# Fetching nine table tiles with SyncE from pair 17 on, and cutting the last group's gathers to the rows it owns, in a graph message-passing kernel

## The chip, the cores and the metric

The kernel runs on one core of one Trainium2 chip. The metric is the device time of one execution in microseconds, as the median of several runs. PE is TensorE, DVE is VectorE, ACT is ScalarE, POOL is GpSimd and SP is SyncE.

## The reference

There are 6,250 nodes with 128 float32 features, and 106,250 edges sorted by destination node, each with a source, a destination, 64 attributes and a weight. What is computed is

```python
ef  = relu(edge_attr @ We1 + be1) @ We2 + be2
ef  = ef * sigmoid(edge_weight[:, None] @ Wt + bt)
msg = relu(concat([x[src], ef]) @ Wn1 + bn1) @ Wn2 + bn2
out = segment_sum(msg, dst, 6250) + x
out = layernorm(x + out)
```

## The kernel before

**Table.** `x @ Wn1[:128] + bn1` is computed once for all nodes, in 13 blocks, and written to a table in DRAM (`node_table`). The first half of the message layer is then a gather of table rows by source node.

**Groups and pairs.** A group is 512 edges, in four tiles of 128. Two groups make a pair, and there are 104 pairs, numbered 0 to 103, in 104 steps and a few more at the end. The last 2,048 edges of the input come first (pairs 0 and 1), and the others follow from edge 0 on. Since 106,250 is no multiple of 2,048, the last group of all (of pair 103) holds 266 edges of its own and 246 that the first group has already. Before the change the first group's copy of them is left out: DVE writes -1 over their destinations (`L1051`, 246 numbers in one partition), so that they match no node of the group's window.

**A step.** In step s, PE transposes the attributes of pair s (`L822`), adds up the messages of pair s-3 by one-hot matmuls (`L804`), multiplies the weighted edge features of pair s-2 (`L845`), and then runs the first layer of pair s (`L858`) and the second layer of pair s-1 (`L870`). Ahead of `L858` it waits for six of the eight gathers of pair s-2. ACT copies sums, applies relu to pair s-3 (`L590`), copies the transposed attributes of pair s (`L624`), makes the sigmoid weights (`L647`) and applies the first relu (`L655`). DVE makes one-hots, counts and sums, and adds the gathered rows to the product of pair s-2 (`pre`, `L1124`), which is the signal `pre_ready`. Every eight or nine pairs, a block of 512 nodes is complete and is normalised and stored between these.

**Gathers.** POOL has one indirect DMA for each tile of 128 rows (`L518`). The first 32 read `x` itself, for pairs 0 to 3, since the table is not there yet. From pair 4 on they read the table, eight for a pair, into a ring of four pairs. Ahead of pair p, POOL waits for `pre` of pair p-4 (p from 8 on), and from pair 20 on (`CLOSE_FROM`) for `pre` of pair p-2.

**Fetched tiles.** In some pairs (`FETCHED`: 13, 25, ..., 97, eight of them) POOL leaves out the eighth tile. SP fetches it row by row instead. In each of its rounds n, `fetch_rows` loads 11 row numbers into registers (`L485`) and issues 11 DMAs of one row each (`L490`), so that 12 rounds fill a tile. SP's round n also loads the attributes `ea` of pair n (`L424`), once PE has transposed those of pair n-4, and its weights `ew` (`L430`), once ACT has made the sigmoids of pair n-4:

```python
            for n in range(BODY, PAIRS):
                sp.wait_ge(eaT_ps, n - BODY + 1)
                load_edges(n)
                sp.wait_ge(tw_ready, n - BODY + 1)
                load_weights_of(n)
                if n == BODY:
                    sp.wait_ge(src_in, 48)
                fetch_rows(n)
```

The rows of the tile of pair p are fetched in rounds p-9 to p+2. In step p, ACT waits for all 128 of them (`rows_in`), and for `pre` of pair p-4, and copies them to the ring (`place_rows`, `L586`). Its own queue is in order, so that everything behind, `L624` of pair p first, comes after this copy.

**The end.** In the steps after the last pair, DVE adds up what is left, `pre` of the last group is made tile by tile, as each of its four gathers lands (`pre_tile`), and PE adds them up in `sum_last`. The last block of nodes is normalised and stored.

Of the kernel before, what the change touches and what calls it, by code (L numbers as in the profile page):

```python
# [79 lines left out]
FETCH_ROWS, FETCH_STEPS = 11, 12  # L80
FETCHED = list(range(13, 98, FETCH_STEPS))


def gnn_kernel(nc, x, src, dst, edge_attr, edge_weight, We1, be1, We2, be2, Wt, bt, Wn1, bn1, Wn2, bn2, out):
# [11 lines left out]
    STEPS = PAIRS + SUPER_LAG - 1  # L96
    ROWS = [P, G - P]
# [14 lines left out]
    with ExitStack() as ctx:  # L112
# [35 lines left out]
        dst_e = sb("dst_e", [P, G, TILES])  # L148
        dst_more = sb("dst_more", [P, TILES])
# [72 lines left out]
        src_cast, dst_cast, dst_moved = sem("src_cast"), sem("dst_cast"), sem("dst_moved")  # L222
        dst_shifted = sem("dst_shifted")
# [185 lines left out]
        def _(sp):  # L409
# [64 lines left out]
            def fetch_rows(n):  # L474

                f, at = divmod(n - (FETCHED[0] - FETCH_STEPS + 3), FETCH_STEPS)
                if not 0 <= f < len(FETCHED) or at * FETCH_ROWS >= P:
                    return
                if f == 0 and at == 0:
                    wait_table(sp)  # L480
                if at == 0 and f > 1:
                    sp.wait_ge(placed, f - 1)
                g = FETCHED[f] * PAIR + PAIR - 1
                parts = range(at * FETCH_ROWS, min((at + 1) * FETCH_ROWS, P))
                rows = nc.values_load_multi_w_load_instructions(  # L485
                    src_rows[g % P:g % P + 1, g // P, :].rearrange("a (p j) -> a j p", j=TILES)
                    [:, ORDER[TILES - 1], parts.start:parts.stop], engines=(SP_ENGINE,), min_val=0, max_val=N - 1,
                    skip_runtime_bounds_check_because="the edge's source node, which the inputs bound")[1]
                for part, row in zip(parts, rows):
                    sp.dma_start(fetched[part:part + 1, f % 2, :], table[bass.ds(row, 1), :])\  # L490
                        .then_inc(rows_in[f % 2], 16)

            for n in range(BODY, PAIRS):
                sp.wait_ge(eaT_ps, n - BODY + 1)
                load_edges(n)
                sp.wait_ge(tw_ready, n - BODY + 1)
                load_weights_of(n)
                if n == BODY:
                    sp.wait_ge(src_in, 48)
                fetch_rows(n)  # L500
            sp.wait_ge(last.y_done, 1)
# [4 lines left out]
        def _(pool):  # L506
# [8 lines left out]
            pool.memset(zero_c[:, :], 0.0).then_inc(zero_ready, 1)  # L515

# [9 lines left out]
            wait_table(pool)  # L526
            for p in range(RAW // PAIR, PAIRS):
# [6 lines left out]
                for q in range(PAIR):  # L534
                    for t in range(TILES):
# [4 lines left out]
                        else:  # L540
                            landed = last_gather_in[0 if q == 0 else 1 + t]
                        gather_rows(gathered[:, p % BODY * PAIR + q, t * C:(t + 1) * C], table,
                                    src_e[:, p * PAIR + q, t:t + 1], landed,
# [4 lines left out]
        def _(act):  # L548
# [56 lines left out]
            def step(i, k):  # L605
# [14 lines left out]
                if s in FETCHED:  # L620
                    place_rows(s)
# [89 lines left out]
        def _(pe):  # L711
# [95 lines left out]
            def step(i, k):  # L807
# [19 lines left out]
                if raw and k == 0:  # L827
                    pe.wait_ge(dst_moved, 2)
                    pe.wait_ge(table_ready, len(JOBS) - 1)
                    for r in range(2):  # L830
                        transpose_ids(1, r)
# [143 lines left out]
        def _(dve):  # L975
# [53 lines left out]
            def ids_part(b):  # L1029
# [15 lines left out]
                if b == 14:  # L1045
# [4 lines left out]
                    dve.wait_ge(dst_shifted, 2)  # L1050
                    nc.vector.memset(ids_f[0:1, 1, 0, 0:SHARED], -1.0).then_inc(dst_moved, 2)  # L1051
# [114 lines left out]
            def step(i, k):  # L1166
# [28 lines left out]
                if isinstance(i, int) and s == PAIRS:  # L1195
                    dve.wait_ge(sum_ps, PAIRS - 2)
                    for q in range(PAIR):
# [7 lines left out]
                if isinstance(i, int) and s == 0:  # L1205
# [3 lines left out]
                    add_raw_bias(0)  # L1209
                if live(i, k, MSG_LAG):  # L1210
# [54 lines left out]
            def pre_tile(at, t):  # L1265
                of = slice(t * C, (t + 1) * C)
                dve.wait_ge(last_gather_in[1 + t], 16)
                make_pre(h[:, at, of], psM[:, 1, of], gathered[:, at, of]).then_inc(last_pre, 1)

# [184 lines left out]
```

## Time and profile before

| | |
|---|---|
| runs, us | 1058.53, 1058.31, 1056.51 |
| median, us | 1058.31 |
| profiled execution, us | 1060.79 |
| its span, us | 1059.0 |
| mean granted clock of TensorE | 0.932 of full speed |
| busy share of the span | PE 82%, POOL 74%, DVE 61%, ACT 56% |
| DMA, mean | 140 GB/s |

The profiled execution took 1060.79 us, of which the span shown is 1059.0 us. Times in the rows are from the start of that span. In a timeline, a row has its start, its duration, the engine, the line, the operation, and in brackets how long the engine had been idle and what released it. The register and branch instructions of an engine are not counted as busy, and a DMA instruction of POOL is: its bar is the time in which POOL writes the descriptors, not the transfer.

### The profile page before, as it was taken

Reading aid. Unit: us, or ns where it says so; the run is one execution under the profiler, and the core shown is the slowest. Engines: PE = TensorE matmul, PEld = TensorE weight load, DVE = VectorE, ACT = ScalarE, POOL = GpSimd, SP = SyncE. Lnnn points to the kernel's source line nnn. Section 1 sums busy time; section 2 is a strip of 40 time slices with the busy share of each in tenths; the row PEclk is TensorE's granted clock in tenths of the full one; section 3 lists DMA queues with packets and bytes.
Section 4 is the critical chain, followed back from the end, with each engine's and each line's share of the span. In section 5 each row is a group of like instructions: output and inputs, shape, how many; then the busy total and the mean of one; then the engine's idle time right before and its main releaser. Section 6 shows DMA issues by size and latency. Waiting matters only on the chain.

```text
span 1059.0 us, 18862 instructions
## 1 busy us (share of the span) xinstructions
PE 865.2 (82%) x5031; PEld 636.0 (60%) x5032; DVE 649.5 (61%) x1688; ACT 590.3 (56%) x657; POOL 782.3 (74%) x833
## 2 busy tenths in 40 slices
PE   6999959988877788787787887888788787787884
PEld 6667636666655566555666665656666565564663
DVE  4767736766664664674556655656556566557566
ACT  5576626665565565564554654655555554555542
POOL 7777777577777777777777777777777777777773
PEclk9999969999999989999898998998899999999897
DMA  8944454445444444454444445444434445444221
GB/s 240 296 147 141 143 172 145 129 152 173 136 132 143 123 143 143 123 153 136 128 128 151 143 120 150 133 134 143 139 118 152 125 133 153 126 141 144 82 52 52
DMA packets 80573, 148.66 MB, mean 140 GB/s; under 512 B 20071, under 2 KB 48934, under 8 KB 80454
## 3 DMA queue, kind: packets, MB, share of 16 engines
q1 hardware_dynamic: 51494, 89.79, 25.5%
q0 software_dynamic: 26368, 54.05, 20.1%
q10 hardware_dynamic: 2592, 3.48, 0.9%
q8 instruction: 45, 0.74, 0.3%
q14 instruction: 74, 0.61, 0.2%
HBM read 140.85 MB, written 6.40 MB: 139 GB/s over the span
## 4 chain that ended last, share of the span: by engine, by line
POOL 45%; issue 21%; PE 15%; DMA 8%; DVE 7%; SPq 2%; ACT 2%; DVEq 1%; ACTq 0%; POOLq 0%
POOL gathered L518 45%; DMA gathered<-node_table,src_e 6%; PE psS L804 4%; PE psM L845 3%; PE psE L870 3%; DVE h L1124 2%; PE psH L858 2%; DMA x_sb<-in_x 1%; SPq L490 1%; ACT h L590 1%; DVE onehot L1130 1%; SPq L485 1%; PE psT L822 1%; ACT tw L647 0%; PE psS L789 0%
## 5 line engine op out<-in xcount | busy, mean ns | idle before, releaser
L518 POOL DMA_INDIRECT gathered<-node_table,src_e x792 | 750.4, 947 | 250.7 <-issue 234.4
L804 PE MATMUL psS<-onehot,h 128*128 128x128 f32 x1656 | 241.7, 306 | 94.7 <-ACT h L590 93.1
L655 ACT ACTIVATE h<-psH,be_c 128x1024 f32<-128x1024 f32 x104 | 115.8, 1113 | 317.4 <-PE psH L858 317.2
L804 PEld LDWEIGHTS psS<-onehot,h 128*128 128x128 f32 x1656 | 223.5, 216 | 112.9 <-issue 58.9
L1124 DVE TENSOR_TENSOR h<-psM,gathered 128x1024 f32<-128x1024 f32 (+1 forms) x104 | 122.8, 1182 | 248.6 <-DMA gathered<-node_table,src_e 211.0
L647 ACT ACTIVATE tw<-ew,bt_c,wt_c 128x1024 f32<-128x1024 f32 x104 | 235.3, 2263 | 14.8 <-DVE efw L1145 14.5
L845 PE MATMUL psM<-wn,efw 128*128 128x128 f32 x1664 | 214.7, 285 | 4.8 <-DVE h L1124 4.8
L870 PE MATMUL psE<-h,we 128*128 128x512 f32 x416 | 212.3, 634 | 0.0
L845 PEld LDWEIGHTS psM<-wn,efw 128*128 128x128 f32 x1664 | 207.9, 203 | 5.6 <-DVE h L1124 5.6
L1145 DVE SCALAR_TENSOR_TENSOR efw<-psE,be_c,tw 128x1024 f32<-128x1024 f32 x104 | 133.2, 1280 | 102.6 <-PE psE L870 101.7
L1130 DVE TENSOR_SCALAR onehot<-split_ids,dst_e 128x65 f32<-128x65 f32 x832 | 174.0, 272 | 0.0
L870 PEld LDWEIGHTS psE<-h,we 128*128 128x128 f32 x416 | 72.7, 195 | 131.6 <-issue 131.6
L858 PE MATMUL psH<-eaT,we 64*128 64x512 f32 x416 | 120.5, 656 | 33.9 <-DMA gathered<-node_table,src_e 20.8
L590 ACT ACTIVATE h<-h 128x1024 f32<-128x1024 f32 (+1 forms) x108 | 110.6, 1026 | 65.1 <-DVE h L1124 64.6
L1138 DVE TENSOR_REDUCE found<-onehot 128x128 f32<-128x512 f32 x104 | 109.8, 1055 | 3.6
L822 PEld LDWEIGHTS psT<-ident,ea 128*128 128x128 f32 x416 | 52.5, 142 | 54.1 <-issue 54.1
L1088 DVE TENSOR_TENSOR acc<-acc,found 128x128 f32 x204 | 58.1, 285 | 21.3 <-issue 17.2
L624 ACT ACTIVATE eaT<-psT 128x512 f32<-128x512 f32 x104 | 61.3, 589 | 12.9 <-PE psT L822 10.4
L822 PE MATMUL psT<-ident,ea 128*128 128x128 f32 x416 | 62.9, 274 | 0.0
L858 PEld LDWEIGHTS psH<-eaT,we 64*128 64x128 f32 x416 | 32.0, 188 | 48.4 <-DMA gathered<-node_table,src_e 26.5
L789 PE MATMUL psS<-wn,staged_own 128*128 128x128 f32 x88 | 21.4, 329 | 36.7 <-ACT h L590 36.7
L789 PEld LDWEIGHTS psS<-wn,staged_own 128*128 128x128 f32 x88 | 15.3, 218 | 41.5 <-issue 41.5
(112 smaller groups left out, 340.6 us busy)
## 6 DMA issues: line engine op xcount, KB each, us to landing
ew<-in_edge_weight SPq DMA_DIRECT2D x104, 512.0 KB
ea<-in_edge_attr SPq DMA_DIRECT2D x104, 256.0 KB, 2.9
fetched<-node_table SPq DMA_DIRECT2D x1024, 0.5 KB
gathered<-node_table,src_e POOLq DMA_INDIRECT x792, 2.5
x_sb<-in_x SPq DMA_DIRECT2D x6, 512.0 KB, 9.4
out_y<-x_sb ACTq DMA_DIRECT2D x12, 256.0 KB
node_table<-gathered SPq DMA_DIRECT2D x7, 256.0 KB, 5.4
node_table<-h SPq DMA_DIRECT2D x4, 256.0 KB, 3.8
```

What stands on the lines that cost most here:

```text
L518: pool.indirect_dma_start(to, None, rows, bass.IndirectOffsetOnAxis(index, 0)).then_inc(landed, by)
L590: return nc.scalar.activation(at, at, ACT.Relu)
L647: nc.scalar.activation(tw[:, s % 2, :].rearrange("c (o i m) -> c o i m", o=2, i=2), ew[s // 2 % 2][:, s % 2 * PAIR:(s % 2 + 1) * PAIR, :] ...
L655: nc.scalar.activation(h1[:, s % 2, :], psH[:, :, :].rearrange("p r e -> p (r e)"), ACT.Relu, bias=be1_c[:, :]).then_inc(h1_ready, 1)
L804: return nc.tensor.matmul(to, h[:, (k - SUM_LAG) % BODY * PAIR + q, t * C:(t + 1) * C], hot, start=(t == 0), stop=(t == TILES - 1))
L822: mm = nc.tensor.transpose(psT[:, (a * PAIR + q) * P:(a * PAIR + q + 1) * P], ea[k // 2][:, k % 2 * PAIR + q, a * P:(a + 1) * P], ident[:, :])
L845: mm = nc.tensor.matmul(psM[:, q, t * P:(t + 1) * P], efw[:, (k - MSG_LAG) % 2, of], wn1[:, 1, :], start=True, stop=True)
L858: mm = nc.tensor.matmul(psH[:, a, :], we1[a * F:(a + 1) * F, :], eaT[a * F:(a + 1) * F, k % 2, :], start=True, stop=True)
L870: mm = nc.tensor.matmul(psE[:, r, :], we2[:, :], h1[:, (k - EF_LAG) % 2, r * GE:(r + 1) * GE], start=True, stop=True)
L1124: return nc.vector.tensor_tensor(to, of, rows, ALU.add)
L1130: made = nc.vector.tensor_scalar(onehot[:, (k - MSG_LAG) % 2, q * TILES + t, :].rearrange("p (a b) -> p a b", b=IDS), split_ids[:, :, 0:ID ...
L1145: nc.vector.scalar_tensor_tensor(efw[:, (k - EF_LAG) % 2, :], psE[:, :, :].rearrange("p r e -> p (r e)"), be2_c[:, :], tw[:, (k - EF_LAG) ...
```

## The change

It has two parts.

1. *Fetched tiles.* SP fetches 13 rows in a round instead of 11, so that 10 rounds fill a tile (nine of 13 rows, one of 11), and `FETCHED` becomes 17, 27, ..., 97, which are nine pairs. The rows of pair p are fetched in rounds p-6 to p+3. ACT copies them in step p+1 instead of p. In SP's round the fetch comes between the load of `ea` and the wait for the load of `ew`.
2. *Shared edges.* The first group keeps its 246 shared edges, and the last group leaves them out. POOL makes `own_edges`, 128 x 4 numbers that are N for an own edge and -1 for a shared one, ahead of its first gather, and DVE takes the minimum of it and the last group's destinations in step 0. DVE's write of -1 (`L1051`) goes, and PE waits for the shifted destinations only. The last four gathers fetch 67, 66, 67 and 66 rows instead of 128.

```diff
-FETCH_ROWS, FETCH_STEPS = 11, 12
-FETCHED = list(range(13, 98, FETCH_STEPS))
+FETCH_ROWS, FETCH_STEPS = 13, 10
+FETCHED = list(range(17, 98, FETCH_STEPS))
...
+    LAST_EDGES = GE - SHARED
...
+        own_edges = sb("own_edges", [P, TILES])
...
             def fetch_rows(n):
-                f, at = divmod(n - (FETCHED[0] - FETCH_STEPS + 3), FETCH_STEPS)
+                f, at = divmod(n - (FETCHED[0] - FETCH_STEPS + 4), FETCH_STEPS)
...
             for n in range(BODY, PAIRS):
                 sp.wait_ge(eaT_ps, n - BODY + 1)
                 load_edges(n)
-                sp.wait_ge(tw_ready, n - BODY + 1)
-                load_weights_of(n)
                 if n == BODY:
                     sp.wait_ge(src_in, 48)
                 fetch_rows(n)
+                sp.wait_ge(tw_ready, n - BODY + 1)
+                load_weights_of(n)
...
             pool.memset(zero_c[:, :], 0.0).then_inc(zero_ready, 1)
+            pool.memset(own_edges[:, :], float(N)).then_inc(own_step, 1)
+            pool.wait_ge(own_step, 1)
+            pool.affine_select(out=own_edges[:, :], in_=own_edges[:, :], compare_op=ALU.is_gt, fill=-1.0,
+                               base=LAST_EDGES, pattern=[[-1, TILES]], channel_multiplier=-TILES).then_inc(own_ready, 1)
...
+            def last_rows(t):
+                return -(-(LAST_EDGES - ORDER[t]) // TILES)
...
-                        gather_rows(gathered[:, p % BODY * PAIR + q, t * C:(t + 1) * C], table,
-                                    src_e[:, p * PAIR + q, t:t + 1], landed,
+                        rows = last_rows(t) if p * PAIR + q == G - 1 else P
+                        gather_rows(gathered[0:rows, p % BODY * PAIR + q, t * C:(t + 1) * C], table,
+                                    src_e[0:rows, p * PAIR + q, t:t + 1], landed,
...
-                if s in FETCHED:
-                    place_rows(s)
+                if s - 1 in FETCHED:
+                    place_rows(s - 1)
...
                 if raw and k == 0:
-                    pe.wait_ge(dst_moved, 2)
+                    pe.wait_ge(dst_shifted, 2)
...
                         move_ids(r)
-                    dve.wait_ge(dst_shifted, 2)
-                    nc.vector.memset(ids_f[0:1, 1, 0, 0:SHARED], -1.0).then_inc(dst_moved, 2)
...
                 if isinstance(i, int) and s == PAIRS:
                     dve.wait_ge(sum_ps, PAIRS - 2)
+                    dve.wait_ge(dst_kept, 1)
...
                     add_raw_bias(0)
+                    keep_own_edges()
...
+            def keep_own_edges():
+                last_dst = dst_of(G - 1).rearrange("p (b a) -> p b a", a=2)
+                dve.wait_ge(dst_e_ready, 2)
+                dve.wait_ge(own_ready, 1)
+                nc.vector.tensor_tensor(last_dst, last_dst, own_edges[:, :].rearrange("p (a b) -> p b a", a=2), ALU.min)\
+                    .then_inc(dst_kept, 1)
```

**SP's queue at a fetching round.** Before, the end of one round of 11 rows and the begin of the next (a DMA of a row has a register instruction, `ISA`, ahead of it):

```order
L490 DMA fetched<-node_table 1x128
L424 DMA ea<-in_edge_attr 128x2x256 [waits eaT_ps]
L430 DMA ew<-in_edge_weight 128x1024 [waits tw_ready]
L485 TENSOR_LOAD src_rows
L490 ISA
L490 DMA fetched<-node_table 1x128
```

The same place after the change:

```order
L493 DMA fetched<-node_table 1x128
L433 DMA ew<-in_edge_weight 128x1024 [waits tw_ready]
L427 DMA ea<-in_edge_attr 128x2x256 [waits eaT_ps]
L488 TENSOR_LOAD src_rows
L493 ISA
L493 DMA fetched<-node_table 1x128
```

The load of `ew` with its wait now stands behind the round's rows, and the load of `ea` and the rows stand together.

**POOL's queue, its begin and its gathers.** Before (the gathers of one form that stand together are one row):

```order
L515 MEMSET zero_c 128x1
L518 DMA h<-in_x,raw_e 128x128 x16
L518 DMA raw_own<-in_x,raw_e 128x128 x16
L518 DMA gathered<-node_table,src_e 128x128 x792
L112 UNCONDITIONAL_BRANCH
```

After:

```order
L518 MEMSET zero_c 128x1
L519 MEMSET own_edges 128x4
L521 AFFINE_SELECT own_edges<-own_edges 128x4
L525 DMA h<-in_x,raw_e 128x128 x16
L525 DMA raw_own<-in_x,raw_e 128x128 x16
L525 DMA gathered<-node_table,src_e 128x128 x787
L525 DMA gathered<-node_table,src_e 67x128
L525 DMA gathered<-node_table,src_e 66x128
L525 DMA gathered<-node_table,src_e 67x128
L525 DMA gathered<-node_table,src_e 66x128
```

Two small instructions are new ahead of the first gather. There are 791 gathers from the table instead of 792, and the last four are the short ones.

**DVE's queue, from the shifted destinations to step 0.** Before:

```order
L1048 CAST span_i<-span_f 80x2
L993 TENSOR_SCALAR h<-h,span_f 80x512
L1051 MEMSET h 1x246
L998 TENSOR_TENSOR h<-psM,bn_all 128x512
L998 TENSOR_TENSOR h<-psE,bn_all 128x512
L982 COPY dst_e<-psM 128x4x128
L982 COPY dst_e<-psM 128x4x80
L998 TENSOR_TENSOR raw_own<-psS,bn_all 128x512
L1145 SCALAR_TENSOR_TENSOR efw<-psE,be_c,tw 128x1024
```

After:

```order
L1060 CAST span_i<-span_f 80x2
L1005 TENSOR_SCALAR h<-h,span_f 80x512
L1010 TENSOR_TENSOR h<-psM,bn_all 128x512
L1010 TENSOR_TENSOR h<-psE,bn_all 128x512
L994 COPY dst_e<-psM 128x4x128
L994 COPY dst_e<-psM 128x4x80
L1010 TENSOR_TENSOR raw_own<-psS,bn_all 128x512
L1287 TENSOR_TENSOR dst_e<-dst_e,own_edges 128x4
L1155 SCALAR_TENSOR_TENSOR efw<-psE,be_c,tw 128x1024
```

The write of -1 is gone, and the minimum is new behind the bias of step 0.

## Rows read from the trace of the kernel before

**Rows 1.** The page: the chain that ended last, by engine.
```profile
POOL 45%; issue 21%; PE 15%; DMA 8%; DVE 7%; SPq 2%; ACT 2%; DVEq 1%; ACTq 0%; POOLq 0%
```

**Rows 2.** The gathers by tile: minimum, median and maximum ns, first and last start.
```profile
L518 POOL DMA_INDIRECT gathered<-node_table,src_e x792: 938/944/1436, 43.8 to 1043.6; - x198
```

**Rows 3.** POOL's timeline where it waited longest.
```profile
84.96 0.94 POOL L518 DMA_INDIRECT gathered<-node_table,src_e  x1 [1.52 <-DVE h L1124]
...
211.37 0.94 POOL L518 DMA_INDIRECT gathered<-node_table,src_e  x1 [8.01 <-DVE h L1124]
...
221.67 0.94 POOL L518 DMA_INDIRECT gathered<-node_table,src_e  x1 [0.62 <-issue]
```

**Rows 4.** Busy time by stretch: PE, PEld, DVE, ACT, POOL; then clock, DMA share, GB/s.
```profile
211.37:1023.05 811.68, 667.11 (x3800) 488.35 (x3800) 490.24 (x1293) 456.71 (x500) 613.84 (x648) 0.93 0.46 135
```

**Rows 5.** ACT's timeline at the first fetched tile (pair 13).
```profile
146.65 0.31 ACT L586 ACTIVATE gathered<-fetched 128x128 f32<-128x128 f32 x1 [16.02 <-DMA fetched<-node_table]
```

**Rows 6.** PE's timeline: transposes of pair 7; first layer of pairs 13, 14, 20.
```profile
85.73 0.60 PE L822 MATMUL psT<-ident,ea 128*128 128x128 f32 x4
...
147.58 2.08 PE L858 MATMUL psH<-eaT,we 64*128 64x512 f32 x4 [12.66 <-ACT eaT L624]
157.71 1.13 PE L858 MATMUL psH<-eaT,we 64*128 64x512 f32 x4
164.94 1.13 PE L858 MATMUL psH<-eaT,we 64*128 64x512 f32 x4
...
207.70 1.13 PE L858 MATMUL psH<-eaT,we 64*128 64x512 f32 x4
```

**Rows 7.** SP's timeline: one round of 11 rows, and a slow load of ew.
```profile
79.67 1.70 SPq L430 DMA_DIRECT2D ew<-in_edge_weight  x1
...
123.34 0.41 SPq L424 DMA_DIRECT2D ea<-in_edge_attr  x1
123.81 0.47 SPq L430 DMA_DIRECT2D ew<-in_edge_weight  x1
127.02 4.44 SPq L490 DMA_DIRECT2D fetched<-node_table  x11
131.51 0.41 SPq L424 DMA_DIRECT2D ea<-in_edge_attr  x1
```

**Rows 8.** The chain: the last row of the first fetched tile.
```profile
145.45 1.17 DMA fetched<-node_table
```

**Rows 9.** SP's waits: us in total, times, longest.
```profile
SPq L430 <- ACT tw L647: 149.4, 73, 4.9
```

**Rows 10.** The chain after the last gather of pair 101.
```profile
1023.05 2.47 DMA gathered<-node_table,src_e
...
1046.93 0.91 PE psM L804 x8
```

**Rows 11.** Timeline of the last two gathers, and DVE's adds that wait for them.
```profile
1042.27 0.98 POOL L518 DMA_INDIRECT gathered<-node_table,src_e  x1 [0.30 <-issue]
...
1043.55 0.96 POOL L518 DMA_INDIRECT gathered<-node_table,src_e  x1 [0.30 <-issue]
...
1045.80 0.64 DVE L1124 TENSOR_TENSOR h<-psM,gathered 128x128 f32<-128x128 f32 x2
```

**Rows 12.** Timeline of POOL ahead of its first gather, and of DVE at L1051 and behind.
```profile
1.20 0.28 POOL L509 TENSOR_SCALAR_AFFINE_SELECT ident<-ident 128x128 f32<-128x128 f32 x1 [0.24 <-POOL ident L507]
...
3.23 1.10 POOL L518 DMA_INDIRECT h<-in_x,raw_e  x1 [1.31 <-DMA raw_e<-in_src]
...
35.68 0.26 DVE L1051 MEMSET h<- 1x246 f32 x1 [0.17 <-DVE h L993]
35.87 0.62 DVE L998 TENSOR_TENSOR h<-psM,bn_all 128x512 f32<-128x512 f32 x1
...
44.54 1.28 DVE L1145 SCALAR_TENSOR_TENSOR efw<-psE,be_c,tw 128x1024 f32<-128x1024 f32 x1 [3.87 <-PE psE L870]
```

**Rows 13.** The page: POOL's DMA queue: packets, MB, share of 16 engines.
```profile
q0 software_dynamic: 26368, 54.05, 20.1%
```

More of the change, by code:

```diff
@@ L221, in gnn_kernel @@
             sem(n) for n in ("raw_xT_ps", "raw_xT_ready", "raw_ps", "raw_ready"))
-        src_cast, dst_cast, dst_moved = sem("src_cast"), sem("dst_cast"), sem("dst_moved")
-        dst_shifted = sem("dst_shifted")
+        own_ready, own_step = sem("own_ready"), sem("own_step")
+        src_cast, dst_cast = sem("src_cast"), sem("dst_cast")
+        dst_shifted, dst_kept = sem("dst_shifted"), sem("dst_kept")
         src_ps, dst_ps, src_e_ready, dst_e_ready = (
```

## The prediction

> **What bounds the kernel now.** I read the chain of waits first. POOL has 45% of it and "issue" 21% [rows 1], which is for the most part the gap between two gathers. The gathers, taken by tile, last 944 ns each [rows 2], and with 0.30 us between two. From the first gather of pair 20 to the last of pair 101 POOL starts 648 more in 811.7 us [rows 4], 1.2526 us each: it hardly rests there. PE, with the larger busy share, waits for it. So the time is POOL's time up to pair 101, plus what follows. POOL rests at three places only [rows 3]: ahead of pair 8 (1.52 us, of which 0.30 are the usual gap), ahead of pair 20 (8.01) and ahead of pair 21 (0.62). That is 1.22 + 7.71 + 0.32 us of real waiting.
>
> Where do the 7.71 us come from? POOL waits for DVE's pre of pair 18. Going back in time, ACT stands still for 16.02 us ahead of the copy of the fetched tile of pair 13 [rows 5], and PE with it for 12.66 us [rows 6]. The tile's last row was issued at 145.45 [rows 8]. SP had begun it in its first round, and its rounds took longer than compute's steps of 7.2 us [rows 6], for one round costs 8.17 us (123.34 to 131.51 [rows 7]). After the copy compute runs at its own pace, and has not caught up when POOL comes to pair 20.
>
> **The change part by part.**
>
> *One gather less.* Eight pairs leave out a tile before, nine after: -1.25 us. Up to pair 20 both leave out one (pair 13, pair 17), so POOL would come to pair 20 at the same time, 211.37 - 7.71 = 203.66.
>
> *The first fetch.* It begins in round 11, which needs the transposes of pair 7, done at 86.3 [rows 6]. The price of a round: 8.17 us for 11 rows, of which 4.44 are the DMAs and 127.02 - 124.28 = 2.74 the loads of row numbers [rows 7], so 0.65 us for each row more and 9.47 us for 13 rows. Every third block of rows took 0.35 us more. Nine rounds are 85.2 + 1.05 us. In the tenth, 3.2 us pass before the first row (3.68 less the load of ew, which now stands behind), 4.2 to the last one's issue, and 1.2 until ACT goes on [rows 5, 8]. With compute 0.3 us earlier (below), the copy can start at 86.0 + 85.2 + 1.05 + 8.6 = 180.9. ACT would be ready for it at about 168 (POOL starts the last gather of pair 15 at 84.7 + 63 x 1.248 = 163.3, it lands 2.5 us later [rows 10], and DVE's add and ACT's relu take 1.2 and 1.1), so **ACT still waits some 12 us**, now later. What matters is what follows: first layer of pair 18 0.93 us after the copy, of pair 19 10.13 and of pair 20 another 7.23 later, as it went at pair 13 [rows 5, 6]: 199.2. Before, POOL started 3.67 us after the first layer of pair 20 (207.70 and 211.37). Now it could at 202.9, and it comes there at 203.7: no wait. A slow issue of ew costs 1.24 us (1.70 instead of 0.46 [rows 7]), and two of eleven such rounds had one. I take a wait of 0.4 us for these. Between 0 and 2.5 all is possible. That is **-7.3 us**, and -0.3 for the wait ahead of pair 21, which has the same cause.
>
> *The later fetches.* Ten rounds cost 9 x 9.47 + 8.17 + 1.05 = 94.5 us, while POOL needs 79 x 1.2526 = 99.0 us for ten pairs. SP is behind by some 12 us and makes up 4.5 in each period: ACT waits about 7 us at pair 27, 3 at pair 37, and for nothing later. At pair 27 the copy comes at 180.5 (the ea of round 21) + 86.3 + 8.6 = 275.4, the first layer of pair 30 at 293.7 and POOL could go on at 297.4. It gets there at 302.7: 5.3 us to spare. If a finished block's work falls in between, it takes up to 5 us of that.
>
> *The new order in SP's round.* The load of ew waits for ACT 73 times, 149 us in total [rows 9], and the rows were queued behind that wait. They now go before. In their turn ew comes some 8.5 us later in its round. Behind it stands the next ea. Both are loaded four steps, 29 us and more, ahead of use, which covers it. Without that cover a late ew would hold ACT by up to those 8.5 us.
>
> *The write of -1.* DVE's next add starts 0.32 us sooner without it [rows 12], and compute with it: up to 0.3 us off the wait ahead of pair 8. The minimum stands in 3.87 us of DVE's idle time ahead of the first second layer [rows 12]. Nothing; without the cover about 0.2 us. POOL's two new instructions cost about 0.7 us (an affine select with its wait took 0.24 + 0.28, and a memset comes to it), in the 1.31 us in which it waits for row numbers [rows 12]. Nothing. Without that cover they would cost their 0.7.
>
> *The short gathers.* The trace has none of fewer than 128 rows. They cost between nothing and 0.94 us each. I take half, but it doesn't matter: from the last gather of pair 101 on (start 1023.05, landed 2.47 us later) the chain is DVE's, then PE's [rows 10]. Only the last gather comes near: it starts at 1043.6, lands at 1046.1, just when DVE adds its tile [rows 11], and PE, whose last bank takes 0.91 us from 1046.93 on [rows 10], uses it at about 1047.6. So their saving is 0, at most 0.5 us.
>
> The last four gathers also meet a question of how a transfer is spread. POOL's queue moved 105,472 rows in 26,368 packets, so four in each, at 129 ns (20.1% of 16 x 1059 us [rows 13]). If 67 rows went through one DMA engine, that would be 17 packets, 2.2 us, where 128 rows on 16 engines are 2 packets, 0.26 us: 1.9 us later. The third short gather, started at 1042.27, would land at 1046.7, DVE's add at 1045.80 would be 0.9 late, and of that 0.5 at most reaches PE. The Trainium skill, DMA: Bandwidth & Descriptors, "Why a DMA increments its semaphore by 16 and not by 1", says that a transfer runs on the largest number of engines up to 16 that divides its outer size, with an exception for some direct copies of this queue: 67 would get one engine and 66 eleven. By that rule the sum would be 0.5 us less; no gather before has such a size, so no row shows it.
>
> *The sum.* -7.3 - 0.3 - 1.25 = -8.9 us, and 0 for the rest. The profiled execution would go from 1060.8 to 1051.9. It lay 2.5 us over the median; on the median, **1058.3 - 8.9 = 1049.4 us**. With both ends of all terms: 1048.1 (10.2 less: no wait at all, 0.3 at pair 8, 0.5 at the end) to 1052.
>
> **The rivals.**
>
> *The copy comes later than that.* ACT waits for SP in both kernels, so each slow issue goes straight into POOL's wait once the 0.8 us to spare are gone. Three slow issues in ten rounds (3.7 us), and a block's work at pair 18 (compute's step with it was up to 1.4 us longer): 3.7 + 1.4 - 0.8 = 4.3 us of the 7.7 stay, 1053.3 us. It is for this that 2 of 11 rounds had one and that a finished block falls near pair 18; against, that from pair 8 to 11 only one was seen. Up to 1056.
>
> *SP becomes the pace (slower).* Ten rounds must fit in POOL's 99.0 us: a round of 13 rows over (99.0 - 8.3)/9 = 10.1 us turns it. At 9.6 there is 5% to spare. With a slow issue of ew in every second round it is 10.2 us, ten rounds 100.8: SP loses 1.8 us in each period, and POOL waits for it eight times. First wait 5.9 instead of 7.7, then 8 x 1.8 = 14.4, less 1.25: 1058.3 + 11.3 = 1069.6 us. For it: nothing hides SP's excess once ACT waits at each copy. Against: such issues were rare.
>
> *The late copy is not the cause.* If the block finished near pair 18 held compute back as much as the copy, POOL's wait at pair 20 stays and only the gather is won: 1057.1 us. The steps behind the copy speak against it: compute was at its own pace from 157.71 on [rows 6], and POOL's wait came only after.
>
> *The edge part doesn't do what it says,* as short gathers may cost as much or land later. It changes the time by 0.5 us at most, 1049.9, and its chance lies within the forecast's.
>
> **How the numbers follow.** Forecast (1048.1 to 1052) 0.57; the copy later (1052 to 1056) 0.24; not the cause 0.07, SP the pace 0.06, the rest 0.06 to both sides. What a measurement of this kernel can tell from no change is 0.2%, 2.1 us, so 1056.2 and below is faster. From the forecast, the later copy and half of the rest: faster 0.85. Within 0.2%: not the cause and a part of the rest, 0.08. Slower: 0.07. The range of 8 in 10 is 1048 to 1055: it takes in the forecast with its bounds, and most of the later copy.
>
> **What would show it.** Right: no wait of POOL over 1.5 us, pair 20's first gather near 203.7 us, ACT's waits for the fetched rows about 12, 7 and 3 us and then none, 1.25 us a gather as before, and DVE's part after pair 101 as long as before. Wrong: a wait of POOL ahead of pair 20 of over 2.5 us, or new ones at pairs 30, 40, ...; rounds of SP over 10 us; ACT waiting for ew; a last group whose gathers land after DVE is ready.

## The result and the profile after

| | before | after |
|---|---|---|
| median of 14 runs, us | 1057.63 | 1054.64 |
| lowest to highest, us | 1056.30 to 1060.95 | 1052.46 to 1059.88 |
| profiled execution, us (its span) | 1060.79 (1059.0) | 1052.46 (1050.7) |

The ratio of after to before is 0.9967, with a 95% interval of [0.9955, 0.9980]: 3.5 us faster (3.0 by the medians), where 8.9 were forecast. The median of 1054.6 lies just inside the stated range, which went up to 1055.0. The two profiled executions differ by 8.3 us, and there the forecast (1060.8 to 1051.9) seems met. That is luck: the profiled execution of before took as long as its slowest runs (1060.95 us at most), and that of after is the fastest of its kernel's.

POOL's timeline after the change, at pair 8 (first row) and at pair 20 (second row), where the kernel before had its two longest waits [rows 3]:

```profile
83.89 0.94 POOL L525 DMA_INDIRECT gathered<-node_table,src_e  x1 [0.30 <-issue]
...
202.54 0.94 POOL L525 DMA_INDIRECT gathered<-node_table,src_e  x1 [0.30 <-issue]
```

POOL has no wait left but the usual 0.30 us between gathers. Pair 20 starts at 202.54, where it started at 211.37.

ACT's timeline at the first fetched tiles (pairs 17, 27 and 37), to be set beside [rows 5]:

```profile
179.28 0.31 ACT L598 ACTIVATE gathered<-fetched 128x128 f32<-128x128 f32 x1 [7.46 <-DMA fetched<-node_table]
...
273.06 0.31 ACT L598 ACTIVATE gathered<-fetched 128x128 f32<-128x128 f32 x1 [6.16 <-DMA fetched<-node_table]
...
368.32 0.29 ACT L598 ACTIVATE gathered<-fetched 128x128 f32<-128x128 f32 x1
```

The copy can start at 179.28 (forecast 180.9) and at 273.06 (275.4), and from pair 37 on ACT doesn't wait for fetched rows. The waits were forecast as 12, 7 and 3 us. The first is 7.46 us, since ACT was ready for it at 171.8 and not at 168. PE behind the first copy, beside [rows 6] (first layers of pairs 18, 19, 20):

```profile
180.21 2.08 PE L870 MATMUL psH<-eaT,we 64*128 64x512 f32 x4 [3.34 <-ACT eaT L636]
...
188.70 1.13 PE L870 MATMUL psH<-eaT,we 64*128 64x512 f32 x4
...
195.92 1.13 PE L870 MATMUL psH<-eaT,we 64*128 64x512 f32 x4
```

SP's round of 13 rows, beside [rows 7]:

```profile
104.45 0.43 SPq L427 DMA_DIRECT2D ea<-in_edge_attr  x1
107.96 5.26 SPq L493 DMA_DIRECT2D fetched<-node_table  x13
113.28 0.37 SPq L433 DMA_DIRECT2D ew<-in_edge_weight  x1
113.70 0.43 SPq L427 DMA_DIRECT2D ea<-in_edge_attr  x1
```

A round takes 9.25 us (forecast 9.47). The loss is at the end. POOL's timeline, the last group's four gathers of 67, 66, 67 and 66 rows:

```profile
1029.13 1.76 POOL L525 DMA_INDIRECT gathered<-node_table,src_e  x1 [0.30 <-issue]
1031.20 0.96 POOL L525 DMA_INDIRECT gathered<-node_table,src_e  x1 [0.30 <-issue]
1032.47 1.76 POOL L525 DMA_INDIRECT gathered<-node_table,src_e  x1 [0.30 <-issue]
1034.53 0.93 POOL L525 DMA_INDIRECT gathered<-node_table,src_e  x1 [0.30 <-issue]
```

and the chain that ended last, beside [rows 10]:

```profile
1032.47 5.24 DMA gathered<-node_table,src_e
1037.73 0.30 DVE h L1134
1038.06 0.32 ACT h L602
1038.42 0.73 PE psM L816 x4
```

The two gathers of 67 rows keep POOL for 1.76 us instead of 0.94, and the second of them lands 5.24 us after its start instead of 2.47. It is now on the chain, and DVE waits 1.72 us for it. From the last gather of pair 101 (started at 1012.39) to the end of the span it takes 38.31 us, where it took 35.95 (1023.05 to 1059.0).

### The profile page after: what moved, and what is told of

Same layout as the page of the kernel before. It is cut to its first block, busy times and chain, and to the rows that moved or that the text cites. A ratio compares the mean times of both kernels' runs of the same rounds, so it can differ in the third digit from the quotient of the medians.

```text
span 1050.7 us, 19245 instructions
## 1 busy us (share of the span) xinstructions
PE 855.4 (81%) x5031; PEld 620.4 (59%) x5032; DVE 650.9 (62%) x1688; ACT 592.1 (56%) x658; POOL 783.0 (75%) x834
## 4 chain that ended last, share of the span: by engine, by line
POOL 47%; issue 24%; PE 8%; SPq 7%; DMA 6%; DVE 5%; ACT 2%; DVEq 1%; POOLq 0%; ACTq 0%
POOL gathered L525 45%; DMA gathered<-node_table,src_e 5%; SPq L493 4%; SPq L488 3%; PE psE L882 2%; PE psS L816 2%; DVE h L1134 2%; PE psH L870 2%; POOL h L525 1%; PE psM L857 1%; DVE onehot L1140 1%; DMA raw_own<-in_x,raw_e 1%; POOL raw_own L525 1%; DVEq L368 1%; ACT h L602 0%
## 5 line engine op out<-in xcount | busy, mean ns | idle before, releaser
L816 PE MATMUL psS<-onehot,h 128*128 128x128 f32 x1656 | 229.9, 295 | 68.2 <-ACT h L602 66.1
L816 PEld LDWEIGHTS psS<-onehot,h 128*128 128x128 f32 x1656 | 213.1, 207 | 86.0 <-issue 47.6
L882 PE MATMUL psE<-h,we 128*128 128x512 f32 x416 | 218.5, 650 | 0.0
L857 PE MATMUL psM<-wn,efw 128*128 128x128 f32 x1664 | 208.4, 280 | 4.8 <-DVE h L1134 4.8
L857 PEld LDWEIGHTS psM<-wn,efw 128*128 128x128 f32 x1664 | 200.3, 197 | 5.6 <-DVE h L1134 5.6
L602 ACT ACTIVATE h<-h 128x1024 f32<-128x1024 f32 (+1 forms) x108 | 110.5, 1026 | 42.8 <-DVE h L1134 42.4
```

Source lines behind the costliest of these rows:

```text
L602: return nc.scalar.activation(at, at, ACT.Relu)
L816: return nc.tensor.matmul(to, h[:, (k - SUM_LAG) % BODY * PAIR + q, t * C:(t + 1) * C], hot, start=(t == 0), stop=(t == TILES - 1))
L857: mm = nc.tensor.matmul(psM[:, q, t * P:(t + 1) * P], efw[:, (k - MSG_LAG) % 2, of], wn1[:, 1, :], start=True, stop=True)
L882: mm = nc.tensor.matmul(psE[:, r, :], we2[:, :], h1[:, (k - EF_LAG) % 2, r * GE:(r + 1) * GE], start=True, stop=True)
```

## The experiments

Two theories stood at first. **A**: the missing gain went at the end, into the gathers of 67 rows. **B**: the waits of POOL differ between executions, and the profiled ones were not typical. A third, **C**, came out of the first four runs: a late start of compute is hidden in the kernel before and shows in the changed one. In what follows, "the end" is the stretch from the start of pair 101's last gather to the end of the span.

### The first part alone

```diff
-FETCH_ROWS, FETCH_STEPS = 11, 12
-FETCHED = list(range(13, 98, FETCH_STEPS))
+FETCH_ROWS, FETCH_STEPS = 13, 10
+FETCHED = list(range(17, 98, FETCH_STEPS))
...
-                f, at = divmod(n - (FETCHED[0] - FETCH_STEPS + 3), FETCH_STEPS)
+                f, at = divmod(n - (FETCHED[0] - FETCH_STEPS + 4), FETCH_STEPS)
...
-                sp.wait_ge(tw_ready, n - BODY + 1)
-                load_weights_of(n)
...
                 fetch_rows(n)
+                sp.wait_ge(tw_ready, n - BODY + 1)
+                load_weights_of(n)
...
-                if s in FETCHED:
-                    place_rows(s)
+                if s - 1 in FETCHED:
+                    place_rows(s - 1)
```

> Only the first part of the change: nine fetched tiles from pair 17 on, in the new order, and 128 rows in each of the last four gathers. Theory A (the shortfall lies at the end: the third short gather takes 1.76 us of POOL and lands 5.24 us after its start, and DVE waits 1.72 us for it): 2.3 us faster than the changed kernel, so 5.3 us faster than the kernel before, ratio 0.995, and DVE's part after pair 101 is 36.0 us as before. Theory B (the shortfall is a wait that most executions have and the profiled ones don't show): no faster than the changed kernel, 3 us below the kernel before.

Median 1052.57 us, ratio to before 0.9949 [0.9935, 0.9963], 5.4 us faster. The end is 36.12 us long. POOL's only long wait is ahead of pair 8:

```profile
85.05 0.94 POOL L518 DMA_INDIRECT gathered<-node_table,src_e  x1 [1.81 <-DVE h L1124]
```

This is what A says, and it is the lowest median of this study. The interval of this ratio touches that of the whole change, so the two times alone hardly separate A from B; the end, 36.1 us long as before and not 38.3, does.

### The second part alone

The edit is the rest of the diff: the mask, the minimum, the dropped write of -1 and the short gathers, with the fetching as in the kernel before.

> Only the second part: short last gathers, and eight tiles fetched from pair 13 on as before. Theory A: the end is 2.3 us longer (38.3 us after the last gather of pair 101), and the time is 2.0 to 2.3 us above the kernel before (ratio 1.002). Theory B: within 0.5 us of the kernel before. In both, POOL still waits ahead of pair 20, by 7 us if the profiled execution of before was typical.

Median 1060.15 us, ratio 1.0015 [1.0004, 1.0025]: 2.05 us above the median of the kernel before (1.6 us by the ratio), and the end is 38.05 us. A holds here too: by itself the second part makes the kernel slower. The two ratios multiply to 0.9964, and the whole change measured 0.9967, so the parts add up. But the waits were not those of the first profile:

```profile
86.80 0.94 POOL L525 DMA_INDIRECT gathered<-node_table,src_e  x1 [3.53 <-DVE h L1134]
...
208.84 0.94 POOL L525 DMA_INDIRECT gathered<-node_table,src_e  x1 [3.53 <-DVE h L1134]
```

3.2 us ahead of pair 8 and 3.2 ahead of pair 20 (and 0.3 ahead of pair 21), instead of 1.2 and 7.7.

### 80 rows in each of the last gathers

```diff
-                return -(-(LAST_EDGES - ORDER[t]) // TILES)
+                return 80
```

> The changed kernel with 80 rows in each of the last four gathers instead of 67, 66, 67, 66 (it fetches some rows that are not used). 80 is a multiple of 16. Theory A, with a transfer on one DMA engine for 67 rows as the cause: each lands about 2.5 us after its start and takes 0.95 us or less of POOL, and the time is that of the first part alone, 1052.3 us. If any transfer of fewer than 128 rows is slow: the same as the changed kernel, 1054.6 us.

Median 1054.07 us (1052.10 to 1056.66, five runs), ratio 0.9956 [0.9942, 0.9969]. POOL's timeline of the four:

```profile
1033.98 0.91 POOL L525 DMA_INDIRECT gathered<-node_table,src_e  x1 [0.30 <-issue]
1035.19 0.91 POOL L525 DMA_INDIRECT gathered<-node_table,src_e  x1 [0.30 <-issue]
1036.40 0.90 POOL L525 DMA_INDIRECT gathered<-node_table,src_e  x1 [0.30 <-issue]
1037.60 0.90 POOL L525 DMA_INDIRECT gathered<-node_table,src_e  x1 [0.30 <-issue]
```

Each takes 0.90 us and lands within 2.5 us, as A expects of a size that divides by 16. The time is not the 1052.3 us that A gave, and by itself it would fit the other theory (1054.6) as well. The profiled execution, the slowest of the five, had 5.14 us of waiting ahead of pair 8, and its end was 37.07 us, with PE late at its begin and not a gather. What a gather of 80 rows saves of POOL's time is 0.04 us.

### The kernel before, once more

No edit.

> The kernel before, looked at once more. The profiled execution of before took 3.2 us over its median. Theory B says that POOL's wait ahead of pair 20 differs between executions: a time near 1057.5 us goes with a wait of about 4.5 us instead of 7.7. Theory A alone has no reason for a difference: the wait would be 7 to 8 us again.

1059.0 us. POOL waits 1.5 us ahead of pair 8 and 5.8 us ahead of pair 20, and the end is 35.93 us:

```profile
85.13 0.94 POOL L518 DMA_INDIRECT gathered<-node_table,src_e  x1 [1.84 <-DVE h L1124]
...
209.55 0.94 POOL L518 DMA_INDIRECT gathered<-node_table,src_e  x1 [6.11 <-DVE h L1124]
```

The same kernel, 1.8 us faster, and the sum of its waits, 7.7 instead of 9.25 us, accounts for 1.6 of them. B holds: the 7.71 us of [rows 3] belong to one execution.

The traces show where the difference comes from. The copy of pair 13's rows came at nearly the same time in the three profiles with this fetching and no late start (146.65, 146.73 here, 147.06 in the second part alone). From the first layer of pair 13 to that of pair 20, PE then took 60.1, 58.2 and 57.2 us, and POOL's first gather of pair 20 followed that layer by 3.67 us each time. In step 17, where a finished block's work begins (`L683` of ACT, `L789` of PE), PE stands still for 2.5 to 2.6 us. Behind that, in the first profile, its granted clock was 0.50 from 178 to 180 us and 0.66 from 180 to 182 (0.50 is 1.2 GHz, 1.00 is 2.4 GHz); in the other two it was 1.00. The same matmuls, before and before again:

```profile
179.99 2.61 PE L804 MATMUL psS<-onehot,h 128*128 128x128 f32 x16
```

```profile
178.85 1.95 PE L804 MATMUL psS<-onehot,h 128*128 128x128 f32 x16
```

The step from pair 16's first layer to pair 17's took 12.16 us instead of 10.71 and 10.61. The rest lies right behind the copy, where PE had stood still for 11 to 13 us: it ran at 0.50 until 154 us, about 153 and about 151.5, and the step took 10.13, 9.69 and 8.73 us.

### A late start, before and with the first part

In both kernels, 16 dependent writes of a scratch tile on DVE in step 3:

```diff
+                if isinstance(i, int) and s == 3:
+                    for n in range(16):
+                        wait(dve, delayed, n)
+                        nc.vector.memset(onehot_more[:, :, :], 0.0).then_inc(delayed, 1)
```

> The kernel before, with 16 dependent writes of a scratch tile on DVE in step 3: compute starts some 4 us later, and nothing else changes. Theory C: in the kernel before a late start is hidden, since ACT waits for SP's rows of pair 13 until 146.7 us whatever compute did, so that POOL's wait ahead of pair 8 grows by up to 4 us, the one ahead of pair 20 shrinks by as much, and the time stays within 0.5 us of the kernel before. Rival D (start and fetch add up): 3 to 4 us slower.

> The same 16 writes in the kernel with the first part of the change alone (1052.6 us). Theory C: here the wait ahead of pair 8 is no longer made good at pair 20, so the late start shows in full: the wait ahead of pair 8 grows from 1.5 to about 5 us, and the time is 3 to 4 us more, 1056 us. Rival D: the same 3 to 4 us as in the kernel before. Rival E (the start isn't on the path in either): no change in both.

In the kernel before: median 1058.40 us, ratio 0.9993 [0.9982, 1.0003], no change. With the first part: 1057.75 us, ratio 0.9992 [0.9979, 1.0006], where it was 0.9949 without the writes. All of its gain is gone, 4.5 us. The delay came out larger than meant: the 16 writes keep DVE for 6.15 us. POOL ahead of pair 8, in the kernel before and with the first part:

```profile
92.59 0.94 POOL L518 DMA_INDIRECT gathered<-node_table,src_e  x1 [9.38 <-DVE h L1124]
```

```profile
92.23 0.94 POOL L518 DMA_INDIRECT gathered<-node_table,src_e  x1 [8.86 <-DVE h L1124]
```

Neither waits ahead of pair 20 any more. The kernel before has its first copy at 145.05, where it had it at 146.65, although compute came 7.7 us later (first layer of pair 12): ACT waited 6.78 us for the rows instead of 16.02. SP sets that moment, not compute. So before the change the two waits of POOL are one: what is lost ahead of pair 8 is won back ahead of pair 20. After it a late start is paid, nearly in full: 6.15 us of writes cost 4.5 us by the ratio and 5.2 by the medians, and in the two profiles POOL waits 7.05 us longer and the time is 7.4 us more. D falls (the kernel before didn't slow down), E falls (the other did), and C stands.

### Full gathers with the bookkeeping of the second part

```diff
-                return -(-(LAST_EDGES - ORDER[t]) // TILES)
+                return P
```

> The changed kernel with full gathers of 128 rows in the last group, so that only the bookkeeping of the second part is left (the mask, the minimum, the dropped write of -1). Theory A (the loss lies in the gathers of 67 rows alone): 1052.6 us, like the first part alone. If the two POOL instructions at the start disturb the start: 1053.5 to 1054.5 us, with a longer wait ahead of pair 8.

Median 1053.86 us over six runs, ratio 0.9949 [0.9933, 0.9965], the very ratio of the first part alone (the runs of before beside it were slower as well, 1058.59 us). The end is 36.23 us. So the mask, the minimum and the dropped write cost nothing and bring nothing that can be told here, and the second part's loss at the end is in the short gathers. That they disturb the start isn't ruled out: the median lies in the range that the expectation gave for this (1053.5 to 1054.5), the wait ahead of pair 8 was 2.80 us and not 1.51, and the interval of the ratio is 1.7 us wide to each side.

### Other sizes of the last gathers

```diff
-                return -(-(LAST_EDGES - ORDER[t]) // TILES)
+                return (127, 68, 96, 67)[t]
```

> The last four gathers fetch 127, 68, 96 and 67 rows. If a transfer runs on the largest number of engines up to 16 that divides its rows (1, 4, 16, 1): POOL needs about 2.5 us for 127 rows, 1.0 for 68, 0.9 for 96 and 1.76 for 67, and 127 rows land some 7 us after their start. If any size but 128 is slow: all four over 1.3 us. If the rows alone count: 0.93, 0.7, 0.8 and 0.7 us, in the order of their sizes.

POOL's timeline of the four, in that order:

```profile
1030.38 2.55 POOL L525 DMA_INDIRECT gathered<-node_table,src_e  x1 [0.31 <-issue]
1033.23 1.11 POOL L525 DMA_INDIRECT gathered<-node_table,src_e  x1 [0.30 <-issue]
1034.65 1.24 POOL L525 DMA_INDIRECT gathered<-node_table,src_e  x1 [0.30 <-issue]
1036.19 1.74 POOL L525 DMA_INDIRECT gathered<-node_table,src_e  x1 [0.30 <-issue]
```

and the landing times of the last eleven gathers, minimum, median and maximum:

```profile
DMA to landing us min/median/max: 2.5/3.2/7.3
```

127 rows take 2.55 us of POOL, where 128 take 0.94, and land 7.3 us after their start. 67 take 1.74. The end is 40.65 us. It isn't a matter of fewer rows, nor of any size but 128: the two primes are the slow ones. The 96 rows took 1.24 us, more than the 0.9 expected. They stand behind the 127, and whether they wait for those or cost this by themselves wasn't tried. About 20 of a run's 774 full gathers ahead of the last two pairs take over 0.96 us too, up to 1.2 to 1.5.

The packets of POOL's queue tell how each gather was split. Its totals, with 80 rows, after, and with mixed rows:

```profile
q0 software_dynamic: 26336, 53.89, 19.5%
```

```profile
q0 software_dynamic: 26592, 53.87, 19.4%
```

```profile
q0 software_dynamic: 26736, 53.92, 19.4%
```

A full gather has 32 packets: 16 of 4,096 bytes, which are eight rows each, and 16 of 4 bytes. One of 80 rows has 16 of five rows instead, one of 66 has eleven of six rows, one of 96 has 16 of six, and one of 68 four shares of 17. Those of 67 and 127 rows are one share each, with 9 and 16 data packets, one behind the other; the last six of the nine start 0.16 us apart. So the numbers of shares for 128, 80, 66, 96, 68, 67 and 127 rows are 16, 16, 11, 16, 4, 1 and 1, each the largest number up to 16 that divides the rows. Where there are fewer than 16 shares, the traces have small packets besides, which make 4 bytes for each row of a share, once for every share that is missing (for the two gathers of 67 rows, 240 packets of 32 bytes and 30 of 12). POOL's time goes with the rows of one share: 0.90 us for 5, 0.93 to 0.96 for 6, 0.94 for 8, 1.11 for 17, 1.76 for 67, 2.55 for 127, which is about 0.014 us for each more, by an estimate from these times. Why it does so isn't shown; that POOL writes descriptors for all 16 shares, missing or not, would fit.

### Before, without its first fetched tile

```diff
-FETCHED = list(range(13, 98, FETCH_STEPS))
+FETCHED = list(range(25, 98, FETCH_STEPS))
```

> The kernel before without its first fetched tile (pairs 25, 37, ..., 97: seven tiles), so that POOL gathers one tile more and nothing is fetched before round 16. If the late copy of pair 13's tile is the cause of POOL's wait ahead of pair 20: no wait there, 1.25 us more of gathers, whatever wait ahead of pair 8 the execution has, and about 4 us less than the kernel before (ratio 0.996). If the block of nodes finished near pair 18 is the cause: the wait stays, and it is 1.2 us slower (1.001).

Median 1054.93 us, ratio 0.9974 [0.9962, 0.9986], 2.8 us faster, although POOL gathers one tile more. There is no wait ahead of pair 20 in its profile, one of 0.75 us ahead of pair 8, and ACT never waits for fetched rows. So without the late copy of pair 13 there is no wait, as the prediction says, and the block of nodes alone makes none: with the tile gone and the block in place the wait is gone. That the block has no part in it isn't shown. In [rows 6] the five steps from pair 15 to pair 20 take 42.8 us where five of 7.23 are 36.2, most of it in step 17, and by this estimate POOL's 7.71 us would be about 1.1 with the copy and without the block. The size was 2.8 instead of 4 us: 1.25 us for the tile leave about 4.0 for the waits.

### The old order in SP's round

```diff
-                fetch_rows(n)
-                sp.wait_ge(tw_ready, n - BODY + 1)
-                load_weights_of(n)
+                sp.wait_ge(tw_ready, n - BODY + 1)
+                load_weights_of(n)
+                fetch_rows(n)
```

It is applied to the first part alone.

> The first part of the change with SP's old order in a round: the wait for the sigmoids and the load of ew ahead of the 13 rows. SP lags at first and doesn't wait there, so ACT's wait for pair 17's tile is 7 to 8 us as before. Later each round would wait some 2 us for ACT and then need 9.3 us, more than POOL's 9.9 us per pair: copies of pairs 47 to 97 come late and the time is 3 us or more over that of the first part alone (1052.6). Rival: the rows fit in all the same, as SP runs up to four steps ahead, and the order is worth nothing (within 0.5 us).

Median 1055.64 us, ratio 0.9977 [0.9965, 0.9989], against 0.9949 with the new order: 3.0 us. The size is as expected, and the place is the other end. SP's queue at the first fetching round:

```profile
87.95 0.38 SPq L424 DMA_DIRECT2D ea<-in_edge_attr  x1
91.22 0.33 SPq L430 DMA_DIRECT2D ew<-in_edge_weight  x1
94.74 5.66 SPq L490 DMA_DIRECT2D fetched<-node_table  x13
```

Here the rows start 6.8 us after `ea`. In the changed kernel they start 3.6 us after it (85.26 and 88.81), because the wait for the sigmoids and ew are behind them. The 3.2 us stay to the end of the first tile: the copy comes at 185.47 and at 279.82, against 181.34 and 275.02 (this execution also started 1.5 us later, and the other lost 1.4 by a slow load of ea), and POOL waits 1.1 us ahead of pair 20, 0.3 ahead of pair 21 and 0.9 ahead of pair 29. At later pairs it waits for nothing. These waits are 2.3 us, and the end is 0.5 us longer.

### The changed kernel, once more

No edit.

> The changed kernel, looked at once more; its profiled execution was the fastest of its runs and had no wait ahead of pair 8. Theory C: a time near 1055 us goes with a wait of 2 to 3 us ahead of pair 8, none ahead of pair 20, and an end of 38.3 us after the last gather of pair 101.

1053.97 us, with 1.4 us of waiting ahead of pair 8, none ahead of pair 20, and an end of 38.11 us:

```profile
84.77 0.94 POOL L525 DMA_INDIRECT gathered<-node_table,src_e  x1 [1.70 <-DVE h L1134]
```

The wait is smaller than the 2 to 3 us expected, and the time with it.

## Why the prediction was wrong

All profiled executions fit one account. POOL's waits are those of its timeline less the usual 0.30 us. What is left is the time, less the waits, less the end, and brought to eight fetched tiles: plus 1.25 us for a ninth, which POOL doesn't gather, and less 1.25 us for one fewer:

| kernel | profiled, us | waits, pair 8 | waits, 20 and later | the end | tiles fetched | left |
|---|---|---|---|---|---|---|
| before | 1060.79 | 1.22 | 8.03 | 35.95 | 8 | 1015.6 |
| before, again | 1059.00 | 1.54 | 6.14 | 35.93 | 8 | 1015.4 |
| before, late start | 1060.45 | 9.08 | 0 | 36.56 | 8 | 1014.8 |
| second part alone | 1061.18 | 3.23 | 3.54 | 38.05 | 8 | 1016.4 |
| without the first tile | 1053.68 | 0.75 | 0 | 35.92 | 7 | 1015.8 |
| first part alone | 1052.38 | 1.51 | 0 | 36.12 | 9 | 1016.0 |
| first part, late start | 1059.80 | 8.56 | 0 | 36.08 | 9 | 1016.4 |
| first part, old order | 1056.52 | 2.77 | 2.28 | 36.64 | 9 | 1016.1 |
| 128 rows | 1053.92 | 2.80 | 0 | 36.23 | 9 | 1016.1 |
| 80 rows | 1056.66 | 5.14 | 0 | 37.07 | 9 | 1015.7 |
| mixed rows | 1056.74 | 2.01 | 0 | 40.65 | 9 | 1015.3 |
| after | 1052.46 | 0 | 0 | 38.31 | 9 | 1015.4 |
| after, again | 1053.97 | 1.40 | 0 | 38.11 | 9 | 1015.7 |

What is left is 1014.8 to 1016.4 us for 13 executions whose times span 8.8 us (some gathers last longer than 0.94 us, 3.1 to 4.6 us in all).

**The mechanism** was right in the main. The rows of pair 13 came late because of SP's rounds, the copy held compute, and POOL paid ahead of pair 20 (shown by leaving the tile out). The prediction has compute at its own pace of 7.2 us from 157.71 on, but its rows 6 show 42.8 us for the five steps from 164.94 to 207.70: step 17 with the block's work is a part of the wait. After the change that step (12.25 us) comes ahead of the copy and falls in ACT's wait for the rows, which is why this wait was 7.46 us and not 12, and from the copy to pair 20's first layer it took 16.6 us, where 18.3 were forecast. The first fetch from pair 17 on ends it: the copy at 179.3 to 181.7 in the profiles of the versions with the new order and no late start but that with 80 rows (184.3), forecast 180.9. Pair 27's copy, the round of 13 rows and the 99 us of ten pairs against SP's 94 came out as worked out. SP did not become the pace.

**First failed step: "The profiled execution would go from 1060.8 to 1051.9. It lay 2.5 us over the median; on the median, 1058.3 - 8.9".** The 8.9 us came from the waits of one execution and were taken off the median unchanged. But the profiled execution lay over the median because of those very waits: in its trace TensorE's granted clock was lower behind the copy and in step 17 than in the two other profiles. By the account above, the median of 1057.6 has 1057.6 - 1015.7 - 35.95 = 6.0 us of waiting, give or take 0.8, and not 9.25, so about 6.0 could be won. The step that looked safe, carrying a difference from the execution to the median, was the wrong one: the term that is removed was also the one that varies.

**Second: "up to 0.3 us off the wait ahead of pair 8".** The wait ahead of pair 8 was treated as fixed and small. It was 0 to 5.1 us in the undelayed profiles, as compute started sooner or later. In the kernel before, this is hidden, since ACT waits for SP at pair 13 whatever compute did: writes of 6.15 us, which brought compute 7.7 us later, changed nothing. The change took that cover away, and the prediction doesn't name it. By the account, the median of after (1054.6, with an end of 38.2 us) has 2.0 us of waiting. So 4.0 us of waits went, where 7.6 were forecast.

**Third: "So their saving is 0, at most 0.5 us".** The saving was a loss: 2.05 us by the second part alone, and 2.1 to 2.4 us more at the end in the profiles with 67 rows. The prediction had the gather of 67 rows land 1.9 us later for one DMA engine, and 0.5 of that reach PE. It missed that POOL too is held, 1.76 us instead of 0.94 for each of the two, so that the third gather starts 20.08 us after pair 101's last (19.22 before). With a landing of 5.24 us instead of 4.4, it comes 25.3 us after that gather, and DVE's tile was due at 22.75. The 1.9 us for the transfer came out by luck: it rests on four rows in each packet, which is the mean of packets of eight rows and of as many of 4 bytes, and the one share has 9 data packets, mostly 0.16 us apart, and not 17 of 0.129. The Trainium skill's rule on the number of engines (DMA: Bandwidth & Descriptors, "Why a DMA increments its semaphore by 16 and not by 1") agrees with what the runs show: 67 and 127 rows in one share, slow on POOL (1.76 and 2.55 us), and 66, 68, 80 and 128 in eleven, four, 16 and 16 shares, not slow (0.90 to 1.14). The records don't name the engines; the shares are counted by their packets. The bound of 0.5 us, which the sum had for this term, was too small.

**"Up to 8.5 us", cost at nothing: the new order.** It costs nothing, but it isn't worth nothing either. It brings 3.0 us (2.8 in the profile), which the prediction had inside the first fetch (3.2 us before the first row, not 3.68 and a wait for the sigmoids) without saying so.

**The sum again, on the median:** -4.0 (waits), -1.25 (one gather less), +2.25 (the end) make -3.0 us. The medians differ by 3.0 us, the ratio says 3.5. This sum closes by its making, since the 4.0 us are worked out from the two medians; what bears them out are the waits in the profiles (7.7 and 9.25 us before, 0 and 1.4 after) and the run without the first tile, which won 4.0 us of waits. A slip besides: the lower end of the prediction's range adds up to 10.1 us less and not 10.2.

**The rivals.** "The copy comes later" and "SP becomes the pace" did not happen. "The late copy is not the cause" is refuted. The edge part did worse than its rival allowed. The first part without the second has a gain of 5.4 us (by the ratio), so that with full gathers the forecast of 8.9 would have been 3.5 us off instead of 5.4.

What stays open: why compute starts sooner or later, by up to 5 us, and why TensorE's clock stayed low longer in one profile than in another. In one profile (80 rows) the chain of the start went through a late load of ea, in that of after through a gather of x that landed 7.1 us after its start. This wasn't tried further.

## What to carry to other kernels

When a profiled execution lies off its kernel's median, ask which wait makes it so before subtracting that wait: it may be the very one that the change removes, and then only the median's share can be won. A wait that is always made good by a later one costs nothing until the later one is removed, so look ahead of a removed stall for waits that it has been absorbing; a delay put in on purpose, before and after the change, shows it. Cutting a gather to just the rows in use can make it slower: count its shares (the largest number up to 16 that divides the rows), round the rows up where there are few (80 rows were as fast as 128), and shorten only a gather that something waits for.

## What the runs showed of the hardware

An indirect gather costs POOL almost the same for 80 rows (0.90 us) as for 128 (0.94 us), 0.93 to 0.96 for 66 (once 1.14), but 1.74 to 1.76 for 67 and 2.55 for 127. The gathers of 67 rows landed 5.1 to 5.6 us after their start and that of 127 rows 7.3 us after, where full ones need 2.5. Those of 66 rows landed after 3.2 to 3.7 us, each of them behind one of 67; by itself none was run. A gather of one row less than full is 2.7 times as long on POOL. The packets show the rows split into equal shares, 16, 11, 4 or one, and POOL's time grows by about 0.014 us with each row of a share.

TensorE's granted clock in one and the same stretch of work differs between executions of one kernel. Behind a standstill of 2.5 us it was 0.50 in one profile and 1.00 in the next, and 16 matmuls took 2.61 and 1.95 us.
